# Logits and transposed masks move from the score ring to the banks of the maxima

## The edit

The logits (`lg`) and the transposed masks (`mt`) of each of the three chunks no longer take a bank of `EB`. They take the next half of `MB`, in the order that the new class `Halves` counts, behind the step's first score product and ahead of its two fills. VectorE reads them there: for the logits the maximum and the subtraction, which ran later from an SBUF copy, and for the masks the copy to SBUF. ScalarE's two copies and the tile `LG` are gone. The unread product stays in both steps.

```diff
-    for name, at in (("wo", WO_AT), ("xt", XT_AT), ("lg", LG_AT), ("mt", MT_AT)):
+    for name, at in (("wo", WO_AT), ("xt", XT_AT)):
...
+class Halves:
+    def __init__(self):
+        self.place = {}
+        for f in range(FILLS + 2 * LEAD):
+            self.add(("fill", f))
+        for v in range(UNITS):
+            for s in range(STEPS):
+                if small_at(v, s):
+                    self.add(small_at(v, s))
+                for f in range(FILLS * (v + 1) + 2 * (s + LEAD), FILLS * (v + 1) + 2 * (s + LEAD) + 2):
+                    if f < FILLS * UNITS:
+                        self.add(("fill", f))
+    def add(self, key):
+        self.place[key] = len(self.place)
...
+            def half_free(key):
+                m = halves.place[key]
+                if m >= 2:
+                    pe.wait_ge(max_taken, m - 1)
+                return m
...
             def logits(c):
                 pe.wait_ge(ring_taken, ring.place["xt", c] + 1)
-                bank = bank_free(("lg", c))
+                m = half_free(("lg", c))
                 for t in range(TPC):
-                    mm = nc.tensor.matmul(bank[:, t * NE:(t + 1) * NE], H2T[:, t * P:(t + 1) * P],
+                    mm = nc.tensor.matmul(MB[:, 2 * (m % 2), t * NE:(t + 1) * NE], H2T[:, t * P:(t + 1) * P],
                                           W[:, W_GATE:W_GATE + NE], start=True, stop=True)
-                mm.then_inc(ring_full, 1)
+                mm.then_inc(max_full, 1)
...
                 score(v, s, 0)
+                if small_at(v, s):
+                    name, c = small_at(v, s)
+                    (logits if name == "lg" else transpose_masks)(c)
                 if f < FILLS * UNITS:
                     fill(f)
                     fill(f + 1)
-                if item_at(v, s) and item_at(v, s)[0] != "y":
+                if item_at(v, s) and item_at(v, s)[0] != "y" or small_at(v, s):
                     keep_clock(bank_free(("score", v, s, 1)), 1)
...
-            def logits_out(c):
-                bank = full(("lg", c))
-                nc.scalar.copy(LG[:, chunk_tiles(c), :], bank[:, 0:TPC * NE].rearrange("p (t e) -> p t e", e=NE)).then_inc(ring_taken, 1)
-
...
-            def masks_out(c):
-                bank = full(("mt", c))
-                nc.scalar.copy(MT[:, :], bank[0:TPC * NE, 0:P]).then_inc(ring_taken, 1)
...
+            def small(name, c):
+                m = halves.place[name, c]
+                dve.wait_ge(max_full, m + 1)
+                if name == "lg":
+                    logits = MB[:, 2 * (m % 2), 0:TPC * NE].rearrange("p (t e) -> p t e", e=NE)
+                    for k in range(LESS_OPS):
+                        less_max(c, k, logits, c + 1, f_lmax, max_taken)
+                else:
+                    nc.vector.tensor_copy(MT[:, :], MB[0:TPC * NE, 2 * (m % 2), 0:P]).then_inc(max_taken, 1)
...
                     f = FILLS * (v + 1) + i + 2 * LEAD
+                    if i % 2 == 0 and small_at(v, i // 2):
+                        small(*small_at(v, i // 2))
                     if f < FILLS * UNITS:
                         top_of(f)
```

More of the change, by code:

```diff
@@ L69 @@
 Y_AT = ((6, 2), (6, 4), (7, 0), (7, 2))
-FEW_FROM, STAT_FROM, LESS_FROM, ROUTE_FROM = (1, 0), (3, 1), (4, 9), (4, 13)
+FEW_FROM, STAT_FROM, ROUTE_FROM = (1, 0), (3, 1), (4, 13)
 STAT_OPS, LESS_OPS, ROUTE_OPS = 7, 2, 8
@@ L110, in item_at, with small_at @@
     return ("y", TPC * c + Y_AT.index((r, s))) if (r, s) in Y_AT and c < NCH - 2 else None
+def small_at(v, s):
+    c, r = behind(v)
+    for name, at in (("lg", LG_AT), ("mt", MT_AT)):
+        if c >= 0 and (r, s) == at:
+            return name, c
 def step_before(v, s):
@@ L149, in build @@
     ring = Ring()
+    halves = Halves()
     with ExitStack() as ctx:
@@ L206, in build @@
         MBC = sb("MBC", [P, TPC, NE, P], BF16)
-        LG, LSUB, LEXP, PROB, TOP, TOPF, EQ0, EQ1, MASK = (
-            sb(n, [P, NT, NE]) for n in ("LG", "LSUB", "LEXP", "PROB", "TOP", "TOPF", "EQ0", "EQ1", "MASK"))
+        LSUB, LEXP, PROB, TOP, TOPF, EQ0, EQ1, MASK = (
+            sb(n, [P, NT, NE]) for n in ("LSUB", "LEXP", "PROB", "TOP", "TOPF", "EQ0", "EQ1", "MASK"))
         TOPI = sb("TOPI", [P, NT, NE], U32)
@@ L262, in build @@
             sem, ("few_loaded", "few_sum", "few_rec", "few_saved", "v_loaded", "v_sum", "recip_loaded", "norm_done"))
-        x1_done, f_stat, f_mv, f_ve, f_rs, xn2_done, f_lmax, f_lsub, f_lexp, f_route = map(
-            sem, ("x1_done", "f_stat", "f_mv", "f_ve", "f_rs", "xn2_done", "f_lmax", "f_lsub", "f_lexp", "f_route"))
+        x1_done, f_stat, f_mv, f_ve, f_rs, xn2_done, f_lmax, f_lexp, f_route = map(
+            sem, ("x1_done", "f_stat", "f_mv", "f_ve", "f_rs", "xn2_done", "f_lmax", "f_lexp", "f_route"))
         mask_saved, mask_loaded, hm_done, y_added, out_saved = map(
@@ L432, in spread_masks @@
             def spread_masks(c):
-                sp.wait_ge(ring_taken, ring.place["mt", c] + 1)
+                sp.wait_ge(max_taken, halves.place["mt", c] + 1)
                 sp.dma_start(masks[c], MT[:, :]).then_inc(mask_saved, 16)
@@ L649, in fill @@
                         pe.wait_ge(k_loaded[p], K_LOADS)
-                if f >= 2:
-                    pe.wait_ge(max_taken, f - 1)
+                m = half_free(("fill", f))
                 for a in range(2):
@@ L654, in fill @@
                     queries = QP[at, p, t * P:(t + 1) * P] if w == 0 else QP[at, p, t:CW:TPC]
-                    mm = nc.tensor.matmul(MB[:, 2 * (f % 2) + a, :], queries,
+                    mm = nc.tensor.matmul(MB[:, 2 * (m % 2) + a, :], queries,
                                           keys(p)[at, n * CW:(n + 1) * CW], start=True, stop=True)
@@ L723, in logits @@
                 pe.wait_ge(ring_taken, ring.place["xt", c] + 1)
-                bank = bank_free(("lg", c))
+                m = half_free(("lg", c))
                 for t in range(TPC):
-                    mm = nc.tensor.matmul(bank[:, t * NE:(t + 1) * NE], H2T[:, t * P:(t + 1) * P],
+                    mm = nc.tensor.matmul(MB[:, 2 * (m % 2), t * NE:(t + 1) * NE], H2T[:, t * P:(t + 1) * P],
                                           W[:, W_GATE:W_GATE + NE], start=True, stop=True)
-                mm.then_inc(ring_full, 1)
+                mm.then_inc(max_full, 1)
             def transpose_masks(c):
                 pe.wait_ge(f_route, 8 * (c + 1))
-                bank = bank_free(("mt", c))
-                nc.tensor.transpose(bank[0:TPC * NE, 0:P], MASK[:, chunk_tiles(c), :].rearrange("p t e -> p (t e)"),
-                                    ident).then_inc(ring_full, 1)
+                m = half_free(("mt", c))
+                nc.tensor.transpose(MB[0:TPC * NE, 2 * (m % 2), 0:P], MASK[:, chunk_tiles(c), :].rearrange("p t e -> p (t e)"),
+                                    ident).then_inc(max_full, 1)
             def experts(n):
@@ L751, in last_experts @@
                 if s == 0:
-                    pe.wait_ge(max_taken, FILLS * UNITS)
+                    pe.wait_ge(max_taken, len(halves.place))
                 if half == 0:
@@ L765, in item @@
                     transpose_h(n)
[L766 to L769, removed]
                 if name == "y":
@@ L1010, in shift_out @@
                 bank = full(("shift", 0))
-                act.wait_ge(max_full, FILLS)
+                act.wait_ge(max_full, halves.place["fill", FILLS - 1] + 1)
                 nc.scalar.copy(QP[PROD:PROD + SHIFT_PARTS, 0, :], bank[PROD:PROD + SHIFT_PARTS, :]).then_inc(ring_taken, 1)
@@ L1069, in shifted_h @@
                                      scale=MODC[:, 3:4]).then_inc(ring_taken, 1)
-            def logits_out(c):
-                bank = full(("lg", c))
-                nc.scalar.copy(LG[:, chunk_tiles(c), :], bank[:, 0:TPC * NE].rearrange("p (t e) -> p t e", e=NE)).then_inc(ring_taken, 1)
             def route_exp(c):
-                act.wait_ge(f_lsub, c + 1)
+                act.wait_ge(max_taken, halves.place["lg", c] + 1)
                 nc.scalar.activation(LEXP[:, chunk_tiles(c), :], LSUB[:, chunk_tiles(c), :], ACT.Exp).then_inc(f_lexp, 1)
-            def masks_out(c):
-                bank = full(("mt", c))
-                nc.scalar.copy(MT[:, :], bank[0:TPC * NE, 0:P]).then_inc(ring_taken, 1)
             def experts_out(n):
@@ L1093, in item @@
                     shifted_h(n)
[L1094 to L1097, removed]
                 if name == "y":
@@ L1248, in top_of @@
                 n, t = divmod(i, TPC)
-                dve.wait_ge(max_full, f + 1)
-                nc.vector.tensor_reduce(TOPS[:, w % 2, :, t, n], MB[:, 2 * (f % 2):2 * (f % 2) + 2, :],
+                m = halves.place["fill", f]
+                dve.wait_ge(max_full, m + 1)
+                nc.vector.tensor_reduce(TOPS[:, w % 2, :, t, n], MB[:, 2 * (m % 2):2 * (m % 2) + 2, :],
                                         AX.X, ALU.max).then_inc(max_taken, 1)
             def negmax(w):
```

(2 more changed lines are left out.)

## The program it belongs to

```python
h = layernorm(x) * (1 + ca) + sa
q, k, v = rope(heads(h @ Wq.T + bq)), rope(heads(h @ Wk.T + bk)), heads(h @ Wv.T + bv)
x = x + ga * (merge(softmax(q @ k.T / sqrt(8)) @ v) @ Wo.T + bo)
h = layernorm(x) * (1 + cb) + sb
logits = h @ gate_w.T
_, top = top_k(softmax(logits), 2)
x = x + gb * sum(h @ w_up[e] @ w_down[e] for e in top)     # row by row
```

## Baseline

| | before |
|---|---|
| time, median of 3 | 783.9 us |
| profiled execution, its time | 783.86 us |
| its span | 782.1 us |
| TensorE busy | 763.2 us (98%) |
| VectorE busy | 668.7 us (86%) |
| ScalarE busy | 591.5 us (76%) |
| GpSimd busy | 111.1 us (14%) |
| chain that ended last | PE 64%, DVE 27%, issue 6% |
| mean granted TensorE clock | 0.995 |

### Profiler output for the unedited kernel

How to read it: one execution, slowest core, us unless ns; L and a number is a source line. 1 busy time by engine, 2 the same in 40 slices (tenths; PEclk the granted TensorE clock), 3 DMA queues, 4 the chain that set the end, 5 groups by cost and what they waited for, 6 DMA issues and landing times.

```text
span 782.1 us, 12404 instructions
## 1 busy us (share of the span) xinstructions
PE 763.2 (98%) x4621; PEld 354.7 (45%) x4621; DVE 668.7 (86%) x842; ACT 591.5 (76%) x1165; POOL 111.1 (14%) x133
## 2 busy tenths in 40 slices
PE   9999999999999999999999999999999999999987
PEld 4564444444444444445544444445544444444443
DVE  8889999999999899897799899897799989899136
ACT  5548888888888788786688788786688878788752
POOL 5560120000000002022000002003000002004012
PEclk9999999999999999999999999999999999999998
DMA  9633111100002000020001000020001000011010
GB/s 345 253 91 116 49 50 52 51 22 21 21 22 62 18 16 16 21 75 22 21 28 57 18 21 22 22 75 21 14 24 53 28 15 14 14 37 47 14 62 14
DMA packets 17986, 38.02 MB, mean 49 GB/s; under 512 B 3982, under 2 KB 4862, under 8 KB 16766
## 3 DMA queue, kind: packets, MB, share of 16 engines
q1 hardware_dynamic: 17494, 36.10, 13.9%
q10 hardware_dynamic: 432, 1.13, 0.4%
HBM read 23.47 MB, written 13.62 MB: 47 GB/s over the span
## 4 chain that ended last, share of the span: by engine, by line
PE 64%; DVE 27%; issue 6%; POOL 2%; ACT 1%; DVEq 0%; POOLq 0%; ACTq 0%
PE XB L703 22%; PE EB L678 20%; DVE TOPS L1250 19%; PE MB L655 15%; PE EB L743 2%; DVE TURNED L1273 2%; PE MB L756 1%; DVE NEGMAX L1257 1%; PE EB L635 1%; POOL MBC L1497 1%; PE XB L576 1%; DVE XG L1428 1%; DVE PR L1207 1%; PE EB L527 0%; DVE STAT L1160 0%
## 5 line engine op out<-in xcount | busy, mean ns | idle before, releaser
L1250 DVE TENSOR_REDUCE TOPS<-MB 128x2 f32<-128x1024 f32 x512 | 605.7, 1217 | 74.4 <-PE MB L655 72.7
L1052 ACT ACTIVATE PR<-EB 128x512 f32<-128x512 f32 x1024 | 536.2, 601 | 115.0 <-PE EB L678 112.7
L703 PE MATMUL XB<-PR,VV 128*16 128x512 f32 x2048 | 269.2, 597 | 0.7 <-ACT PR L1052 0.7
L678 PE MATMUL EB<-QP,KR 35*128 35x512 f32 x768 | 218.0, 472 | 0.4
L678 PEld LDWEIGHTS EB<-QP,KR 35*128 35x128 f32 x768 | 105.9, 187 | 184.8 <-ACT PR L1052 177.5
L655 PE MATMUL MB<-KR,QP 33*128 33x512 f32 x768 | 169.0, 491 | 5.4 <-DVE TOPS L1250 3.5
L655 PEld LDWEIGHTS MB<-KR,QP 33*128 33x128 f32 x768 | 117.8, 307 | 40.6 <-DVE TOPS L1250 38.8
L1528 POOL TENSOR_TENSOR HILO<-NEGMAX,HILO 128x8 fp32r<-128x8 f32 x31 | 6.6, 213 | 580.1 <-DVE HILO L1264 580.1
L678 PE MATMUL EB<-QP,K 35*128 35x512 f32 (+1 forms) x256 | 71.3, 466 | 0.0
L678 PEld LDWEIGHTS EB<-QP,K 35*128 35x128 f32 (+1 forms) x256 | 36.1, 188 | 62.9 <-ACT PR L1052 62.6
L703 PEld LDWEIGHTS XB<-PR,VV 128*16 128x16 f32 x2048 | 33.4, 94 | 64.3 <-ACT PR L1052 38.2
(11 more groups left out here) (191 smaller groups left out, 316.6 us busy)
## 6 DMA issues: line engine op xcount, KB each, us to landing
attn_sums<-AS SPq DMA_DIRECT2D x31, 256.0 KB
QP<-q_parts SPq DMA_DIRECT2D x124, 32.0 KB
KR<-k_parts SPq DMA_DIRECT2D x24, 128.0 KB
MBC<-masks SPq DMA_DIRECT2D x3, 1024.0 KB, 4.5
EARLY<-rope SPq DMA_DIRECT2D x4, 512.0 KB, 9.4
EARLY<-w_up SPq DMA_DIRECT2D x1, 2048.0 KB, 14.0
EARLY<-w_down SPq DMA_DIRECT2D x1, 2048.0 KB, 18.7
k_parts<-PART SPq DMA_DIRECT2D x4, 512.0 KB, 4.4
```

The source lines that it names most:

```text
L678: nc.tensor.matmul(bank, keys(v % NP)[at, tile * P:(tile + 1) * P], QP[at, v % NP, :], start=True, stop=True).then_inc(ring_full, 1)
L703: mm = nc.tensor.matmul(XB[32 * j:32 * j + VW, :], VV[:, q, 2 * s + e, col:col + VW], PR[:, s % 2, j, :], start=(s == 0), stop=(s == STEPS ...
L1052: nc.scalar.activation(PR[:, s % 2, j, :], bank, ACT.Exp, scale=SCALE).then_inc(ring_taken, 1)
L1250: nc.vector.tensor_reduce(TOPS[:, w % 2, :, t, n], MB[:, 2 * (f % 2):2 * (f % 2) + 2, :], AX.X, ALU.max).then_inc(max_taken, 1)
```

## Forecast, written ahead of the run

TensorE was taken to bound the kernel: per chunk 0.3 us of new stall, 0.1 us returned, 0.1 us for the masks, together +0.3, three times +0.9 us, giving 784.8 us, range 783.0 to 786.8.

## Measured

Slower: a run takes 7.1% more time than it did.

The changed kernel takes 858.2 us (median of 12 executions, 837.71 to 865.36), against 783.9 us before: slower by 9.5% in the median. The ratio with its interval, 1.0708 [1.0686, 1.0729], is taken over the four shortest of the twelve (837.71 to 843.52 us, mean clock 0.904 to 0.910), since the times lie in groups. The range forecast, 783.0 to 786.8 us, holds none of them.

A forecast was written before the change was run, and what follows sets the result against it.

The forecast's parts named there:

- TensorE bounds the kernel where the change acts: Around the logits steps: the step's extra 1.04 us is TensorE's own, and waits of ScalarE and VectorE are idle time.
- no rival that it named: Slower end: waits on VectorE paid fully, 787.2 us (slower 0.27); faster end: ScalarE's wait a real limit, some 782 (faster 0.13).
- The logits' products and the unread product: In the logits step on TensorE: both stay, the former only moving behind the first score product; no cost counted.
- The pause behind the logits: TensorE's second fill waits for VectorE's two operations: 0.5 us to a free bank, some 0.2 covered, 0.3 us new stall.
- their new place: Logits' products behind the step's first score product instead of at its head: no price given.
- the hand-over: In the logits step, the maxima's bank passing from VectorE back to TensorE's second fill: 0.3 us of new stall.
- The two operations of VectorE that leave a crowded stretch: Logits' maximum and subtraction leave the stretch after 323 us, where VectorE has no idle time: perhaps 0.1 us returned.
- The masks: Their copy, 0.26 us on ScalarE, becomes VectorE work between two maxima: may cost 0.1 us a chunk.
- ScalarE's 1.09 us of idle time: ScalarE waits for the logits, held up by TensorE, so removing its copies counts nothing; faster end if a real limit.
- The strongest rival named, both hand-overs paid in full: Fills serial behind VectorE: 0.6 us at logits, 0.5 us at masks, three times, 787.2 us; slower given 0.27.

## Review

### Why the prediction was wrong

The main cause is TensorE's clock. In each of the three steps with the logits it falls from its full level (granted 1.00, 2.4 GHz) to its half level (0.50, 1.2 GHz) and stays there for 61, 65 and 92 us in the changed kernel's trace. A plain step then lasts 4.04 us instead of 2.60. By the mean clock, 0.871 instead of 0.995, some 215 us more stand at half; at (4.04 - 2.60) / 4.04 that is 77 of the 81.4 us by which the span grew. With the logits alone put back as they were, and the masks still moved, the kernel took 784.89 us, at a full clock in all 11 executions.

Point by point:

- That TensorE bounds the kernel where the change acts was right, and it was the reason to look at its clock. The prediction never did: it took every step at the full clock, and no rival that it named has the clock in it.
- The logits' products and the unread product were said to stay, so that only new waits counted. This step failed. The same products in another order and with a pause between them lost the clock. Either can do it. With the logits in the new place but in the old bank, with no wait for VectorE, the kernel took 831.94 to 860.37 us in four executions of four. With the old place and a pause of about 0.9 us between the two fills it took 860.77 to 862.48 us in three executions of four (787.92 in the fourth). With the logits at the head of their step but still read by VectorE out of the maxima's banks, a profiled execution kept the clock and took 785.78 us, and three others took 811.75 to 814.41 us: the bank and the reader don't lose the clock each time, but the runs don't clear them of a part in it.
- The unread product was counted as one that stays and changes nothing. It costs little: without it the logits step of the kernel before lasts 3.58 us instead of 3.64. But it is what held the clock: that kernel without its three unread products in the logits steps, otherwise unchanged, took 784.18 to 860.43 us in five executions of six (950.86 in the sixth), and its trace shows the same three falls. The kernel before stood at an edge, and its trace, with a full clock in all three logits steps, doesn't show an edge.
- The pause behind the logits was put at 0.3 us, and their new place at nothing. At a full clock the step from value products to value products went from 3.64 to 4.28 us, in the changed kernel with three unread products in the step ahead: 0.64 us more. Half of it is the order, at which the prediction gave no price: with the new place in the old bank, with nothing waiting for VectorE, the step lasts 3.96 us. The 0.32 us left are the size that was forecast for the hand-over; the weight load of the second fill is seen to wait 0.27 us for VectorE's subtraction.
- The two operations of VectorE that leave a crowded stretch were to return 0.1 us. They return 0.15 us: with VectorE reading the logits in their step and the clock kept, the step that they left lasts 2.58 to 2.60 us instead of 2.74 to 2.75.
- The masks were to cost 0.1 us. Their move, alone, costs 0.30 us a step and 1.0 us in all: the right sign, three times too small.
- ScalarE's 1.09 us of idle time ahead of the old copy was counted as worth nothing, and no run shows a gain from its end. With the unread product between the two fills the logits step lasts 4.08 us, 0.44 more than before; with the other terms that is 3 x (0.44 - 0.15 + 0.30) = 1.8 us, or 785.7 us, and the one execution of that kernel that kept its clock took 786.02 us.

At a full clock the change would cost 3 x (0.64 - 0.15 + 0.30) = 2.4 us and take some 786.3 us, an estimate from these steps. No execution of the changed kernel kept its clock, but the one with three unread products ahead of each logits step, 0.51 us a step dearer, took 787.72 to 787.97 us where it kept it, and the estimate plus three times 0.51 is 787.8. So the sum would have stayed within the range forecast, with a term missing and another three times too small. The strongest rival named, both hand-overs paid in full (787.2 us), comes 0.9 us above it.

The Trainium skill, on the page "TensorE: Matmul & The Clock Gate", in its Part 1 under "What's actually happening", says that "the default state is throttled, and activity releases the throttle", and gives the two states as 1.2 and 2.4 GHz. The trace agrees on the two levels, 0.50 and 1.00. That the half level is the default no run here shows, and time recorded as busy did not release it: 59.09 us of it stayed at 0.50. The same page, under "A second HAM failure mode: psum-queue depth-cycling", tells of a kernel in which TensorE idles briefly between groups of products so often that its clock swings; here TensorE counts as busy for all of the 3.18 us from the logits to the next value products in the changed kernel, and the clock still fell.

Left open: what exactly the clock goes by. Three more unread products in each logits step, or three in the step ahead of it, made falls rarer (about 10 in 18 logits steps and 10 in 24, against 32 in 36 of the changed kernel, counted from the executions' times at some 25 us a fall) but ended them in neither case. With the unread product between the fills, two logits steps of one execution, 2.67 and 2.65 us from logits to value products, differed in it. Why some executions fall and others don't, no trace shows.

### What to carry to other kernels

Where a kernel holds TensorE's clock by unread products, each of its steps with small products or a wait is a place that a reordering can break, and the price isn't the wait but everything that runs until the clock comes back: here 0.64 us more in a step came with 61 to 92 us at the half level, some 25 us lost a fall. Before moving a product, mark in the trace what TensorE does around it, and see whether a kernel one unread product poorer still holds its clock. After a change, read the granted clock first; and since falls come in some executions and not in others, time several.

### What the runs showed of the hardware

- The same kind of steps stood at either level. In the changed kernel 59.09 us behind the first logits, with TensorE recorded busy for all of them (236 matmul records, against 376 in the same stretch before), stayed at 0.50; before, the clock stood at 1.00 from the start to 761 us.
- The first two falls ended in every trace while the experts' products ran (16 matmul records of 128 rows by 128 columns, 2.48 us in the changed kernel's first). The third ended in the last unit, in three traces (the new place in the old bank, the added pause, three unread products ahead) before any experts' product there, in steps with two unread products: at 807.5, 803.8 and 805.5 us.
- One unread product of 0.40 us per logits step, 0.06 us of the step's length, separates the kernel before, at 783.3 to 785.4 us in 46 executions of 47, from 784.18 to 860.43 us without it in five executions of six.
- One execution of the kernel before in 47 took 925.23 us, at a mean clock of 0.782. Two other times are beyond three falls: 980.1 us with the unread product between the fills and 950.86 us for the kernel before without its unread products in the logits steps, at means of 0.717 and 0.749. None of them has a trace, so where the clock stood low there is open.
